# A two-layer graph network on one core: in layer 0, one of five one-hots shared by VectorE and ScalarE, and ScalarE's unpacking moved behind its first one-hot

## The chip, the cores and the metric

The kernel runs on one core of a Trainium2 chip. The metric is the device time of one execution in microseconds (us), as the median of several runs.

## What is computed

A graph has 3125 nodes with 48 features and 103125 edges, sorted by their target `dst`. Two layers follow each other. Layer 0 sums messages, layer 1 takes their maximum.

```python
def _L0_gnn_ref(node_feat, edge_feat, src, dst, eps):
    m = jax.nn.relu(node_feat[src] + edge_feat)
    neigh = jax.ops.segment_sum(m, dst, num_segments=N_NODES)
    return (1.0 + eps[0]) * node_feat + neigh

def _L1_gnn_ref(h, theta_w, theta_b, phi_w, phi_b, src, dst):
    phi_all = h @ phi_w.T + phi_b
    diff = h[dst] - h[src]
    e = diff @ theta_w.T + theta_b + phi_all[src]
    out = jax.ops.segment_max(e, dst, num_segments=N_NODES)
    return jnp.where(jnp.isneginf(out), 0.0, out)

h = jnp.maximum(_layernorm(x, axis=-1), 0.0)
x = x + _L0_gnn_ref(h, edge_attr_48, src, dst, L0_gnn_eps)
h = jnp.maximum(_layernorm(x, axis=-1), 0.0)
x = x + _L1_gnn_ref(h, theta_w, theta_b, phi_w, phi_b, src, dst)
```

## The kernel before

Each of the 128 partitions holds a run of 806 consecutive edges. They are worked through in 26 chunks of 31 edges per partition (`T`), in layer 0 and then again in layer 1. For every edge a row of a node table (the source node's features) has to be fetched, and this is shared by two ways.

**Gathers.** 15 of the 31 edges (`G`) are fetched from the table in HBM by GpSimd's indirect DMAs, one instruction for 128 rows (L496), into `gat` (layer 0) or `attr` (layer 1). Two buffers alternate; chunk k may be gathered when chunk k - 2 has been added (`added`, L484). In the last chunk of layer 0 two more edges go this way.

**Matmuls with one-hots.** The other 16 edges (`Q`) are fetched by TensorE. The table is cut into 25 tiles of 128 nodes, taken as 5 slices h = 0 to 4 of 5 tiles each. A key of each edge, broadcast to all partitions in `keyraw`, is compared with the partition's number plus 128 h. The result is the one-hot of slice h, 128 x 2052 elements. VectorE makes one in a single comparison (L912, `onehot_of`). ScalarE makes one in two steps: `find_gap` (L578) writes the distance into `gap`, and `close_gap` (L583) writes max(0, 1 - distance). There is one `gap` buffer. TensorE multiplies each one-hot by the table's five tiles in two parts (L1252): per chunk 4 groups of 4 edges, in each group 5 slices of 8 matmuls, 160 in all. Ahead of the first group it waits for the one-hot of each slice in the order of `ORDER[L]`, whose entries are (slice, VectorE pieces wanted, ScalarE pieces wanted).

**Pieces.** `DVE_PIECES[L]` and `ACT_PIECES[L]` list what each engine makes for a chunk, as (slice, first half, last half). (2, 0, 1) is the first half of slice 2's one-hot, (2, 1, 2) the second. `DN` and `AN` are the counts, by which semaphores are counted on all engines.

**VectorE** (`chunk`, L1033) does in a turn for chunk k: a one-hot of chunk k + 1, pick 0, the scan of chunk k - 1 (three instructions, L919), pick 1, a one-hot, pick 2, a one-hot, in layer 0 the add of the gathered rows (`add_gathered`, L989), pick 3. A pick (L962, L975) chooses the right tile's product for 4 edges and waits for TensorE's group. After pick 3 and the add, `summed` lets ScalarE write the message (`fill_msg`, L628).

**ScalarE** (`chunk`, L638) makes its pieces for chunk k + 1 and does `take_scanned` for chunk k: `unpack` the last scan's result (L618), `spread_keep` (L622), and in layer 0 `lift_attr` (L636, which the add waits for) and the first `count_row` (L566, L568). Then it waits for `summed`, writes the message, copies a mask (L547) and does the second `count_row`. Two row-finding matmuls per chunk (L1232) wait for these counts, as their PSUM bank is single. In layer 0 `take_scanned` stands behind the first `find_gap`; in layer 1 it stands behind the second.

**SP** waits for both engines' pieces and loads the next keys, waits for the unpacking and stores the chunk's 744 KB, and in layer 0 waits for the message and loads the attributes of the chunk after the next.

The order on each engine is written out by hand in these functions; only the even and odd chunks of the middle run in a hardware loop. Behind layer 0 come the lookup of each node's last edge (GpSimd, L537), the second layer norm and the table of layer 1.

Of the kernel before, what the change touches and what calls it, by code (L numbers as in the profile page):

```python
# [19 lines left out]
def gnn_two_layer_kernel(nc, x, src, src_cols, dst, edge_attr, eps, theta_t, theta_b, phi_t, phi_b, out):  # L20
# [36 lines left out]
    def wide(L, m):  # L57

        return int(L == 1 and m % 4 == 3)

    DVE_PIECES = [[(h, 0, 2) for h in range(3)], [(0, 0, 2), (1, 0, 2), (2, 0, 1)]]
    ACT_PIECES = [[(h, 0, 2) for h in range(3, 5)], [(3, 0, 2), (4, 0, 2), (2, 1, 2)]]
    DN, AN = ([len(p) for p in pieces] for pieces in (DVE_PIECES, ACT_PIECES))

    ORDER = [[(0, 1, 0), (1, 2, 0), (2, 3, 0), (3, 3, 1), (4, 3, 2)], [(0, 1, 0), (1, 2, 0), (3, 2, 1), (4, 2, 2), (2, 3, 3)]]

    FT = 16
    NF = D // FT  # L70
# [28 lines left out]
    with ExitStack() as ctx:  # L99
# [443 lines left out]
        def _(act):  # L543
# [14 lines left out]
            def cast_part(L, g, n, tile, a, b):  # L558
                if n:
                    act.wait_ge(rest_ready[L][n - 1], g + 1)  # L560
                nc.scalar.copy(of_tiles(n, a, b), flat_tiles(tile if n == 0 else atab, a, b)).then_inc(part_cast[L][n], 1)  # L561
# [12 lines left out]
            def find_gap(L, n, s, r, w, piece):  # L574

                h, half0, half1 = piece
                act.wait_ge(key_in[L][s], 16 * (r + 1))
                nc.scalar.activation(gap_of(w, half0, half1), keys_of(s, w, half0, half1), ACT.Abs, bias=below[:, h:h + 1]  # L578
                                     ).then_inc(gap_made, 1)
                act.wait_ge(gap_made, n + 1)  # L580
# [17 lines left out]
            for g in range(2):  # L598
                act.wait_ge(table_ready[0], g + 1)
                cast_part(0, g, 0, hid, *FIRST[g])  # L600
            find_gap(0, 0, 0, 0, 0, ACT_PIECES[0][0])
            for g in range(2):
                cast_part(0, g, 1, hid, *FIRST[g])
            close_gap(0, 0, 0, ACT_PIECES[0][0])
            for n, piece in enumerate(ACT_PIECES[0][1:]):
                act.wait_ge(onehot_act[0], n + 1)
# [31 lines left out]
            def chunk(L, k, m, i, r, nexts, first=False):  # L638

                s, w = m % 2, wide(L, m + 1)
                pieces = ACT_PIECES[L]
                n = AN[0] * CHUNKS * L + AN[L] * (k + 1)
                act.wait_ge(onehot_act[L], AN[L] * (k + 1))
                find_gap(L, n, 1 - s, r + s, w, pieces[0])

                def take_scanned():
                    if not first:
                        unpack(L, NF * k, 1 - s, r + s - 1, state[1 - s])  # L650
                    spread_keep(L, k, keep)
                    if L == 0:
                        lift_attr(k, s, r)
                    if L == 0 and not first:
                        count_row(k - 1, 0)

                if L == 0:
                    take_scanned()

                if not first:  # L660
                    act.wait_ge(groups_done[L], NS * k)
                close_gap(L, 1 - s, w, pieces[0])
                for j, piece in enumerate(pieces[1:]):
                    act.wait_ge(onehot_act[L], AN[L] * (k + 1) + j + 1)
                    find_gap(L, n + j + 1, 1 - s, r + s, w, piece)
                    if L == 1 and j == 0:

                        take_scanned()
                    close_gap(L, 1 - s, w, piece)
                if L == 0 and first:  # L670
                    select_rows(0, 1)
                if L == 0:

                    act.wait_ge(summed, k + 1)
                else:
                    act.wait_ge(gathered[1][s], 16 * brought(i, m))
                fill_msg(L, msgs[L][s], s, (0, Q + wide(1, m))[L])
                if L == 1:
                    act.wait_ge(psum_read[1], NS * (k + 1) + 2)
                if nexts:  # L680
                    load_mine(L, k + 2, s)
                if L == 0 and not first:
                    count_row(k - 1, 1)
                if L == 0 and first:
                    select_rows(1, BLOCKS)
# [85 lines left out]
            chunks(0)  # L771
            for n, piece in enumerate(ACT_PIECES[1]):
                find_gap(1, AN[0] * CHUNKS + n, 0, 0, 0, piece)
# [62 lines left out]
        def _(dve):  # L836
# [70 lines left out]
            def onehot_of(L, k, s, r, n, w=0):  # L907


                dve.wait_ge(key_in[L][s], 16 * (r + 1))  # L910
                h, half0, half1 = DVE_PIECES[L][n]
                nc.vector.tensor_scalar(piece_of(s, w, DVE_PIECES[L][n]), keys_of(s, w, half0, half1), level[:, h:h + 1], None,  # L912
                                        ALU.is_equal).then_inc(onehot_dve[L], 1)
# [311 lines left out]
        def _(pe):  # L1225
# [8 lines left out]
            def gather_chunk(L, k, m, first=False, blocks=BLOCKS, looks=(1, NS - 1), end=Q):  # L1234
# [4 lines left out]
                for j in list(range(NS - 1)) + [EXTRA_SUB] * w + [NS - 1]:  # L1239
                    qs = [Q] if j == EXTRA_SUB else range(SUB * j, min(SUB * (j + 1), end))  # L1240
                    if j < EXTRA_SUB:
                        pe.wait_ge(psum_read[L], NS * k + j + 1)
                    for n_group, (h, by_dve, by_act) in enumerate(ORDER[L]):
                        if j == 0 and by_dve:
# [109 lines left out]
```

## Time and profile before

| | |
|---|---|
| median of 3 runs | 1091.74 us (1091.05 to 1091.99) |
| profiled execution, its own time | 1091.57 us |
| profiled execution, span from first to last instruction | 1089.8 us |
| layer 0's gathers on GpSimd, first to last start | 17.8 to 506.7 us |
| layer 1's gathers on GpSimd, first to last start | 559.8 to 1042.3 us |

The times of rows are microseconds from the start of the span. A duration is that of the engine; "idle before" is the time in which the engine did nothing ahead of an instruction, with what ended that time. "issue" there means that the engine waited for nothing that the profile shows. L12 is line 12 of the kernel.

### The profile page before, as it was taken

What the parts mean: (1) busy time and instruction counts of PE and PEld (TensorE: products, weight loads), DVE (VectorE), ACT (ScalarE), POOL (GpSimd) and SP (SyncE); (2) the same over time, 40 slices, a digit from 0 to 9 for tenths busy, and PEclk for the clock granted to TensorE, in tenths of its full rate; (3) what the DMA queues carried; (4) which work ended last, traced back from release to release, by engine and by line L of the source; (5) the groups of instructions that cost most, each with busy time, mean ns of one, the idle gap of its engine ahead of it and who ended that gap; (6) DMA issues with size and microseconds to landing.
All of it is one profiled execution on the core that took longest, in us unless ns stands there. A gap on an engine that the chain in (4) does not pass through costs nothing. (4 is left out here: it accounts for less than half of the span.)

```text
span 1089.8 us, 22791 instructions
## 1 busy us (share of the span) xinstructions
PE 997.2 (92%) x8600; PEld 986.5 (91%) x8600; DVE 934.3 (86%) x1442; ACT 833.7 (76%) x695; POOL 797.9 (73%) x858
## 2 busy tenths in 40 slices
PE   3989999999999999995779999999999999999940
PEld 3989999999999999994679999999999999999940
DVE  9989999999999999997758888888889888888752
ACT  6898889888888988887465887888787878788610
POOL 6777777777777777775747777777777777777755
PEclk9999999999999999998569999999999999999955
DMA  7344444444434344442122333333333332323222
GB/s 212 75 124 141 126 138 129 132 134 117 147 99 155 107 144 121 142 123 90 27 48 75 82 97 88 98 84 95 86 96 86 95 88 68 114 67 96 76 46 34
DMA packets 73346, 111.70 MB, mean 102 GB/s; under 512 B 29214, under 2 KB 62814, under 8 KB 73308
## 3 DMA queue, kind: packets, MB, share of 16 engines
q1 hardware_dynamic: 46620, 90.83, 23.9%
q0 software_dynamic: 26688, 20.40, 13.2%
q8 instruction: 19, 0.31, 0.1%
q14 instruction: 19, 0.16, 0.0%
HBM read 69.52 MB, written 41.65 MB: 102 GB/s over the span
## 5 line engine op out<-in xcount | busy, mean ns | idle before, releaser
L1252 PE MATMUL banks<-parts,onehot 128*128 128x240 f32 x8340 | 953.8, 276 | 25.3 <-ACT parts L561 19.7
L1252 PEld LDWEIGHTS banks<-parts,onehot 128*128 128x128 f32 x8340 | 948.0, 190 | 28.0 <-ACT parts L561 19.9
L496 POOL DMA_INDIRECT gat<-table_d,src_i x392 | 370.7, 946 | 125.8 <-issue 119.1
L496 POOL DMA_INDIRECT attr<-table_d,src_i x386 | 366.0, 948 | 127.7 <-issue 117.3
L912 DVE TENSOR_SCALAR onehot<-keyraw,level 128x2052 fp32r<-128x2052 f16 (+1 forms) x156 | 328.7, 2108 | 9.1 <-DVE attr L975 6.6
L962 DVE COPY_PREDICATED banks<-mine,banks 128x192 f32<-128x192 uint8 (+2 forms) x642 | 268.6, 418 | 75.1 <-PE banks L1252 52.2
L578 ACT ACTIVATE gap<-keyraw,below 128x1026 f16<-128x1026 f16 (+2 forms) x130 | 240.2, 1847 | 3.6 <-DVE same L1017 0.4
L583 ACT ACTIVATE onehot<-gap 128x1026 fp32r<-128x1026 f16 (+2 forms) x130 | 228.7, 1759 | 2.9
L618 ACT COPY rows<-state 128x1488 f32<-128x1488 f32 x50 | 149.1, 2982 | 70.3 <-DVE state L919 64.5
L628 ACT ACTIVATE msg<-attr 128x1488 f32<-128x1488 f32 (+1 forms) x38 | 94.4, 2485 | 53.3 <-DMA attr<-table_d,src_i 46.2
L919 DVE TENSOR_TENSOR_SCAN state<-banks,msg 128x512 f32<-128x512 f32 x114 | 131.2, 1206 | 1.3
L537 POOL DMA_INDIRECT val<-scan_d,end_i x50 | 48.2, 964 | 28.2 <-issue 21.5
L628 ACT ACTIVATE rowsel<-attr 128x720 f32<-128x720 f32 (+1 forms) x12 | 17.9, 1495 | 35.6 <-DMA attr<-table_d,src_i 35.6
L919 DVE TENSOR_TENSOR_SCAN state<-banks,rowsel 128x512 f32<-128x512 f32 x36 | 41.4, 1206 | 0.4
L975 DVE TENSOR_TENSOR attr<-banks,attr 128x192 f32<-128x192 f32 x104 | 37.0, 356 | 3.6
L989 DVE TENSOR_TENSOR attr<-banks,gat 128x720 f32<-128x720 f32 (+2 forms) x27 | 23.7, 876 | 9.3 <-DMA gat<-table_d,src_i 8.8
L568 ACT ACTIVATE signed<-banks,node 128x403 bf16<-128x403 f32 x50 | 30.0, 601 | 0.9 <-PE banks L1232 0.9
L622 ACT ACTIVATE banks<-same 128x496 f32 (+2 forms) x52 | 30.5, 587 | 0.1
L978 DVE COPY rowsel<-banks 128x192 f32<-128x192 f32 (+2 forms) x58 | 28.3, 488 | 2.0
L978 DVE COPY msg<-banks 128x192 f32<-128x192 f32 x52 | 26.9, 516 | 1.8
L1286 PE MATMUL banks<-carry,fixsel 128*128 128x49 f32 x100 | 21.8, 414 | 0.6 <-DVE carry L1162 0.6
L1286 PEld LDWEIGHTS banks<-carry,fixsel 128*128 128x128 f32 x100 | 21.5, 332 | 0.9 <-DVE carry L1162 0.9
(154 smaller groups left out, 263.4 us busy)
## 6 DMA issues: line engine op xcount, KB each, us to landing
scan_d<-rows SPq DMA_DIRECT2D x50, 744.0 KB, 3.4
keyraw<-key_d SPq DMA_DIRECT2D x46, 513.0 KB
attr<-in_edge_attr_dram SPq DMA_DIRECT2D x24, 744.0 KB, 4.5
gat<-table_d,src_i POOLq DMA_INDIRECT x392, 2.5
attr<-table_d,src_i POOLq DMA_INDIRECT x386, 2.5
keyraw<-key_d SPq DMA_DIRECT2D x6, 544.5 KB
scan_d<-rows SPq DMA_DIRECT2D x2, 600.0 KB, 2.9
val<-scan_d,end_i POOLq DMA_INDIRECT x50, 2.4
```

The source lines that it names most:

```text
L496: nc.gpsimd.indirect_dma_start(out=place, out_offset=None, in_=table_d[L].ap(), in_offset=bass.IndirectOffsetOnAxis(ap=src_i[:, of:of + 1] ...
L537: nc.gpsimd.indirect_dma_start(out=val[:, a, :], out_offset=None, in_=scan_d[L].ap(), in_offset=bass.IndirectOffsetOnAxis(ap=end_i[:, a:a ...
L578: nc.scalar.activation(gap_of(w, half0, half1), keys_of(s, w, half0, half1), ACT.Abs, bias=below[:, h:h + 1]).then_inc(gap_made, 1)
L583: nc.scalar.activation(piece_of(s, w, piece), gap_of(w, *piece[1:]), ACT.Relu, bias=1.0, scale=-1.0).then_inc(onehot_act[L], 1)
L618: nc.scalar.copy(rows[s][:, t0:t1, :], tile[:, :, 1:t1 - t0 + 1].rearrange("p f t -> p t f")).then_inc(unpacked[L], 1)
L628: nc.scalar.activation(to[:, :, t0 + 1:T + 1].rearrange("p f t -> p t f"), attr[s][:, t0:T, :], ACT.Relu if L == 0 else ACT.Copy).then_inc ...
L912: nc.vector.tensor_scalar(piece_of(s, w, DVE_PIECES[L][n]), keys_of(s, w, half0, half1), level[:, h:h + 1], None, ALU.is_equal).then_inc(o ...
L919: nc.vector.tensor_tensor_scan(to[:, n * w:(n + 1) * w], keep_part, msg_part[:, n * w:(n + 1) * w], 0.0, *scan_ops(L)).then_inc(scanned[L], 1)
L962: return nc.vector.copy_predicated(to, mine[s][:, bit, q0:q0 + n].unsqueeze(2).to_broadcast([P, n, width * D]), ps[:, 0:n, a * D:b * D])
L978: turned = nc.vector.tensor_copy(to, ps[:, 0:n, 0:D])
L1252: last_one = nc.tensor.matmul(place, onehots(s, w)[:, h, q * P:(q + 1) * P], parts[:, n, h:A:H, :], start=(n_group == 0 and o % 2 == 0 and ...
L1286: last_one = nc.tensor.matmul(banks[:, bank, o:o + D + 1], fixsel[:, a * P:(a + 1) * P], carry[:], start=True, stop=True)
```

## The change

In layer 0 the table of pieces, the order of slices and the place of `take_scanned` become what they are in layer 1.

```diff
-    DVE_PIECES = [[(h, 0, 2) for h in range(3)], [(0, 0, 2), (1, 0, 2), (2, 0, 1)]]
-    ACT_PIECES = [[(h, 0, 2) for h in range(3, 5)], [(3, 0, 2), (4, 0, 2), (2, 1, 2)]]
+    DVE_PIECES = [[(0, 0, 2), (1, 0, 2), (2, 0, 1)]] * 2
+    ACT_PIECES = [[(3, 0, 2), (4, 0, 2), (2, 1, 2)]] * 2
     DN, AN = ([len(p) for p in pieces] for pieces in (DVE_PIECES, ACT_PIECES))
 
-    ORDER = [[(0, 1, 0), (1, 2, 0), (2, 3, 0), (3, 3, 1), (4, 3, 2)], [(0, 1, 0), (1, 2, 0), (3, 2, 1), (4, 2, 2), (2, 3, 3)]]
+    ORDER = [[(0, 1, 0), (1, 2, 0), (3, 2, 1), (4, 2, 2), (2, 3, 3)]] * 2
...
-                if L == 0:
-                    take_scanned()
 
                 if not first:
                     act.wait_ge(groups_done[L], NS * k)
@@
                     find_gap(L, n + j + 1, 1 - s, r + s, w, piece)
-                    if L == 1 and j == 0:
+                    if j == 0:
 
                         take_scanned()
                     close_gap(L, 1 - s, w, piece)
```

ScalarE in layer 0, one turn (chunk 23, the first behind the loop), before. L578 is a gap, L583 a one-hot, L618 the unpacking, L636 the lift, L568 the sign of a row count, L628 the message.

```order
L578 ACTIVATE gap<-keyraw,below 128x2052
L618 COPY rows<-state 128x1488
L622 ACTIVATE banks<-same 128x16x31
L636 COPY banks<-attr 128x720
L566 COPY rowno<-banks 128x1
L568 ACTIVATE signed,signs<-banks,node 128x403
L583 ACTIVATE onehot<-gap 128x2052
L578 ACTIVATE gap<-keyraw,below 128x2052
L583 ACTIVATE onehot<-gap 128x2052
L628 ACTIVATE msg<-attr 128x31x48
```

The same turn with the change; the lines of the program are two less behind the moved call.

```order
L578 ACTIVATE gap<-keyraw,below 128x2052
L583 ACTIVATE onehot<-gap 128x2052
L578 ACTIVATE gap<-keyraw,below 128x2052
L618 COPY rows<-state 128x1488
L622 ACTIVATE banks<-same 128x16x31
L636 COPY banks<-attr 128x720
L566 COPY rowno<-banks 128x1
L568 ACTIVATE signed,signs<-banks,node 128x403
L583 ACTIVATE onehot<-gap 128x2052
L578 ACTIVATE gap<-keyraw,below 128x1026
L583 ACTIVATE onehot<-gap 128x3x342
L628 ACTIVATE msg<-attr 128x31x48
```

A one-hot and a gap have moved ahead of the unpacking, and a gap and a one-hot of half the size stand ahead of the message.

VectorE in layer 0, the second half of a turn (chunk 1), before. L912 is a one-hot, L962 and L975 are a pick, L989 is the add of the gathered rows.

```order
L912 TENSOR_SCALAR onehot<-keyraw,level 128x2052
L962 COPY_PREDICATED banks<-mine,banks 128x4x96
L962 COPY_PREDICATED banks<-mine,banks 128x4x48 x2
L975 TENSOR_TENSOR attr<-banks,attr 128x192
L912 TENSOR_SCALAR onehot<-keyraw,level 128x2052
L989 TENSOR_TENSOR attr<-banks,gat 128x720
```

The same with the change:

```order
L910 TENSOR_SCALAR onehot<-keyraw,level 128x2052
L960 COPY_PREDICATED banks<-mine,banks 128x4x96
L960 COPY_PREDICATED banks<-mine,banks 128x4x48 x2
L973 TENSOR_TENSOR attr<-banks,attr 128x192
L910 TENSOR_SCALAR onehot<-keyraw,level 128x3x342
L987 TENSOR_TENSOR attr<-banks,gat 128x720
```

Nothing has moved there; the one-hot ahead of the add has half the size.

## Rows read from the trace of the kernel before

**Rows 1.** The page: busy us, share of the span and instructions of each engine.
```profile
PE 997.2 (92%) x8600; PEld 986.5 (91%) x8600; DVE 934.3 (86%) x1442; ACT 833.7 (76%) x695; POOL 797.9 (73%) x858
```

**Rows 2.** The page's groups, the gathers: busy, mean ns | idle before, releaser.
```profile
L496 POOL DMA_INDIRECT gat<-table_d,src_i x392 | 370.7, 946 | 125.8 <-issue 119.1
L496 POOL DMA_INDIRECT attr<-table_d,src_i x386 | 366.0, 948 | 127.7 <-issue 117.3
```

**Rows 3.** One line's instructions, L496: duration ns min/median/max, first and last start.
```profile
L496 POOL DMA_INDIRECT gat<-table_d,src_i x392: 940/944/1219, 17.8 to 506.7; - x196
...
DMA to landing us min/median/max: 2.4/2.5/3.5
```

**Rows 4.** Timeline of TensorE: start, us, instruction [idle before].
```profile
57.93 0.33 PE L1232 MATMUL banks<-dst_c,rowsel 128*128 128x403 f16 x1 [1.13 <-ACT signed L568]
...
63.72 5.62 PE L1252 MATMUL banks<-parts,onehot 128*128 128x240 f32 x48 [1.84 <-ACT onehot L583]
...
402.63 0.33 PE L1232 MATMUL banks<-dst_c,rowsel 128*128 128x403 f16 x1
...
420.96 0.33 PE L1232 MATMUL banks<-dst_c,rowsel 128*128 128x403 f16 x1
```

**Rows 5.** The waits of the whole span: us in total, times, longest.
```profile
PE banks L1252 <- ACT onehot L583: 4.8, 8, 1.8
```

**Rows 6.** Timeline of VectorE, the end of layer 0.
```profile
506.89 0.26 DVE L975 TENSOR_TENSOR attr<-banks,attr 128x96 f32<-128x96 f32 x1
509.24 0.46 DVE L989 TENSOR_TENSOR attr<-banks,gat 128x288 f32<-128x288 f32 x1 [2.09 <-DMA gat<-table_d,src_i]
```

**Rows 7.** Groups by form, VectorE's one-hots, 60 to 460 us and 620 to 1000 us.
```profile
L912 DVE TENSOR_SCALAR onehot<-keyraw,level 128x2052 fp32r<-128x2052 f16 x64 | 150.0, 2344 | 8.0 <-DVE attr L975 6.6
...
L912 DVE TENSOR_SCALAR onehot<-keyraw,level 128x1026 fp32r<-128x1026 f16 x15 | 13.6, 904 | 0.0
```

**Rows 8.** Timeline of VectorE, the adds of chunks 2 and 12.
```profile
79.25 0.91 DVE L989 TENSOR_TENSOR attr<-banks,gat 128x720 f32<-128x720 f32 x1 [0.96 <-DMA gat<-table_d,src_i]
...
263.31 0.91 DVE L989 TENSOR_TENSOR attr<-banks,gat 128x720 f32<-128x720 f32 x1 [0.74 <-DMA gat<-table_d,src_i]
```

**Rows 9.** Timeline of ScalarE, a turn of layer 0 and parts of the last turn.
```profile
250.53 1.99 ACT L578 ACTIVATE gap<-keyraw,below 128x2052 f16<-128x2052 f16 x1
254.79 3.00 ACT L618 COPY rows<-state 128x1488 f32<-128x1488 f32 x1 [2.26 <-DVE state L919]
...
265.96 3.01 ACT L628 ACTIVATE msg<-attr 128x1488 f32<-128x1488 f32 x1 [0.54 <-DVEq L995]
...
269.43 2.00 ACT L578 ACTIVATE gap<-keyraw,below 128x2052 f16<-128x2052 f16 x1
...
475.31 2.01 ACT L578 ACTIVATE gap<-keyraw,below 128x2052 f16<-128x2052 f16 x1
...
488.34 1.92 ACT L583 ACTIVATE onehot<-gap 128x2052 fp32r<-128x2052 f16 x1
```

**Rows 10.** Timeline of ScalarE, a turn of layer 1.
```profile
768.63 1.93 ACT L583 ACTIVATE onehot<-gap 128x2052 fp32r<-128x2052 f16 x1
...
772.62 2.98 ACT L618 COPY rows<-state 128x1488 f32<-128x1488 f32 x1
...
777.97 1.15 ACT L578 ACTIVATE gap<-keyraw,below 128x1026 f16<-128x1026 f16 x1
779.15 1.06 ACT L583 ACTIVATE onehot<-gap 128x1026 fp32r<-128x1026 f16 x1
```

**Rows 11.** Timeline of GpSimd, the last gather of chunk 2.
```profile
73.42 0.94 POOL L496 DMA_INDIRECT gat<-table_d,src_i  x1 [0.30 <-issue]
```

**Rows 12.** Timeline of SP's queue, the store in the last but one turn.
```profile
482.64 0.36 SPq L379 DMA_DIRECT2D scan_d<-rows  x1
```

**Rows 13.** Timeline of ScalarE, the beginning of layer 0.
```profile
41.20 3.02 ACT L628 ACTIVATE msg<-attr 128x1488 f32<-128x1488 f32 x1 [3.01 <-DVEq L995]
...
50.78 2.01 ACT L578 ACTIVATE gap<-keyraw,below 128x2052 f16<-128x2052 f16 x1 [0.35 <-ACT rowsel L699]
```

## The prediction

> **What bounds the kernel now.** The page's busy shares come first. TensorE is busy 92% of the span, VectorE 86%, ScalarE 76% and GpSimd 73% [rows 1]. This seems to say that TensorE sets the pace and that GpSimd has a quarter of its time free.
>
> The second view is the one of GpSimd's gathers. Layer 0 has 392 of them: 15 for each of 26 chunks, and 2 extra. The mean gather is shown as 946 ns, and ahead of the 391 after the first stand 119.1 us of "issue", 0.305 us each [rows 2]. GpSimd waited for no semaphore between them; its idle share is the cost of issuing. The first starts at 17.8, the last at 506.7 [rows 3]: 488.9 / 391 = 1.250 us apart, so 15 take 18.76 us.
>
> The third view is TensorE's timeline. From one row-finding matmul to the same one a chunk later it needs 18.33 us without a stall (402.63 to 420.96) [rows 4]. That is 0.43 us less than GpSimd's 18.76. TensorE can't use this lead: the waits show 8 stalls on ScalarE's one-hot, 4.8 us together, after which it runs in step with the gathers [rows 5].
>
> The fourth view is the end of layer 0 on VectorE. Its last pick ends at 507.15; then it is idle 2.09 us until the last gather has landed, and adds it at 509.24 [rows 6], 2.5 us after that gather's start, which is the median landing [rows 3]. So the end of layer 0 is the start of the gathers, 391 pitches and one landing, and the other engines are about 2.1 us early there. Everything later hangs behind it, and its code stays the same.
>
> **The change part by part.** *VectorE.* Its third one-hot of a chunk takes 2.344 us in full, and 0.904 us as a half in layer 1 [rows 7]. That frees 1.44 us in each of 26 chunks, 37 us. VectorE waits last for the gather (0.74 us before 263.31) [rows 8], and there the freed time becomes a longer wait for the same landing, some 0.7 + 1.4 = 2.1 us in a late chunk. The ends are 0, and a gain of the 4.8 us of stalls if no landing mattered. I take 0, by the 2.09 us at the end of the layer, which is the place that decides.
>
> *ScalarE.* From the first gap of one turn to that of the next are 269.43 - 250.53 = 18.90 us, of which 2.26 and 0.54 are idle: 16.10 of work [rows 9]. The half piece adds 1.18 for the gap and 1.06 for the one-hot, as layer 1 shows it [rows 10]. That makes 18.34, or 18.3 where the next operation overlaps. It is level with TensorE's 18.33 and 0.4 below GpSimd's 18.76, a thin cover. At the end of the layer I take 0; when this cover is gone is worked out as the second rival.
>
> *The order on TensorE.* Slices 3 and 4 come third and fourth and slice 2 last, which now needs both engines. Its last half stands ready once a turn's work is done but for the message, the mask copy and the sign (265.96 to 269.43, 3.47 us): 16.10 - 3.47 + 2.24 = 14.9 us after the turn's start. In the last turn that is 475.31 + 14.9 = 490.2; today slice 4, then the last, is ready at 488.34 + 1.92 = 490.3 [rows 9]. TensorE waits for the same moment. Taken: 0.
>
> *Unpacking moved back.* Unpacking, spread, lift and row count now stand behind one more one-hot and one more gap, 4.0 us (768.63 to 772.62) [rows 10]. In late chunks 2.3 us of it is idle time today, the wait for the scan [rows 9]. So unpacking starts some 6.0 us after the turn's start, at 481.3, and SP's store of 744 KB goes out 3.0 later, at 484.3 instead of 482.64 [rows 12]. The last gather of that chunk starts 17 pitches before 506.7, at 485.4; the store was 2.8 us ahead of it and will be 1.1 ahead. A gather lands 2.4 to 3.5 us after its start [rows 3]. One add came 5.83 us after its chunk's last gather began (79.25 against 73.42) [rows 8, 11]. So a landing may be late by nothing, by 1.0, or by 3.3 us at most, and 2.1 of it are free at the end: 0 to 1.2 us. I take 0, by the landings, which are the nearer row, since the late add may have had another cause. SP's later issues behind that store (a key and the attributes of the chunk after the next) stay a chunk ahead of their use.
>
> *The beginning.* Two half pieces, 4.5 us, come ahead of ScalarE's first message, and fill the 3.0 us in which it idles before 41.20. The next turn starts at 50.78 + 1.5 = 52.3 instead of 50.78 [rows 13]. TensorE was let go at 57.93 by that turn's sign, 7.15 us after its start [rows 4]. Now it is let go at 52.3 + 7.15 + 4.0 = 63.4. The last piece of the turn is ready at 52.3 + 14.9 = 67.2, and TensorE's fifth slice starts at about 67.3, not at 63.72 [rows 4]: 3.6 us late. The same slice of the last chunk is 23 chunks on, 67.3 + 23 x 18.33 = 488.9, and is held today until 490.3 [rows 9]. So the loss is made good with 1.4 us to spare, and 2.1 more at the end. The ends are 0 and 3.6; taken: 0.
>
> *GpSimd.* Its queue holds nothing new. It may run until the buffer's last add is due: chunk 14's gathers start at 17.8 + 210 x 1.250 = 280.3 and need chunk 12's add, finished at 264.2 [rows 8]. With 16 us of slack an add that is 4 us later changes nothing. As to its pitch, the gathers take 946 ns on average in layer 0 and 948 in layer 1, where VectorE has the half piece already [rows 2]. By this row VectorE's lighter work brings 0.
>
> The Trainium skill (SBUF — State Buffer, section SBUF: two separate sides) says that a VectorE operation in a two-port mode locks GpSimd out, so that it can't write its descriptors. By that rule less work on VectorE can quicken the gathers, and the sum would be the third rival's; these rows speak against it.
>
> **The sum.** It is 0 in each part. The profiled execution took 1091.57 us (span 1089.8), 0.17 below the median of the runs, 1091.74. The forecast is **1091.7 us**. A measurement of this kernel can tell about 0.2%, 2.2 us, from no change.
>
> **The rivals.**
> *1. TensorE is the bound, and its stalls go away: faster.* For it speak its 92% and the 4.8 us of waits for ScalarE's one-hot [rows 1, 5]. Without them: 1091.7 - 4.8 = 1086.9. Against it speaks the wait of 2.09 us for the last landing, when TensorE and VectorE are through [rows 6]. Chance 3%.
>
> *2. ScalarE becomes the bound of layer 0: slower.* Its turns run from 52.3 to the last at 475.31, 23 of them: 18.39 us each, or 18.48 with the 2.1 us at the end. From there on each 0.1 us costs 2.3 us. For it: 18.3 of work is only 0.2 below, and any wait for a scan, a sum or a row comes on top. Against it: unpacking will be reached at 250.53 + 6.0 = 256.5, and the scan that it waits for is there at 254.79 [rows 9]; and the half piece was measured. At 18.7 the time is 1091.7 + 23 x 0.22 = 1096.8. Chance 7%.
>
> *3. The gathers are quickened: faster.* The shortest took 940 ns, the mean 946 [rows 2, 3]. If all that difference came from VectorE and went, 392 x 6 ns = 2.4 us are gained: 1089.3. Chance 1%, as layer 1 shows no such gain.
>
> *4. The landing is late.* The store meets the last gathers, and the layer ends up to 1.2 us later: 1092.9. Chance 12%; still within 0.2%.
>
> That the change does not do what it says is excluded by the order of the instructions, which has the half piece in every chunk on both engines.
>
> **How the numbers follow.** The forecast has 77%. With rival 4 that is 89%, of which I give 1% to "slower" for a late landing on a slow run. Same 0.88, slower 0.07 + 0.01, faster 0.03 + 0.01. Below, the range takes the 0.7 us by which the lowest run lies under the median, and as much again for the start, where single gathers took up to 1.219 us [rows 3]. Above, it holds rival 4 and 1 us of rival 2: **1090.4 to 1093.9**.
>
> **What would show it.** If the steps are right, the gathers run from 17.8 to 506.7 with only "issue" ahead of them, and layer 1's first gather starts where it did. ScalarE's busy time in layer 0 is up by 26 x 2.2 = 57 us, and VectorE's down by 37. VectorE waits about 2 us for the landing in each late chunk. TensorE stalls some 5 us before the row matmul near 63 and has made it good by the last chunk. The forecast is wrong if VectorE's wait ahead of the layer's last add is gone while the last gather starts at 506.7: rival 2 or 4 has then decided. It is wrong too if the gathers' pitch is not 1.25 us.

## The result, and the profile after

The change is slower by 0.22%: median 1094.05 us (1092.96 to 1094.73, 8 runs) against 1091.61 us (1091.05 to 1092.51, 8 runs) of the kernel before on the same chip, ratio 1.0022 with a 95% interval of 1.0014 to 1.0031, some 2.4 us. The forecast was 1091.7. There are two profiles of each kernel. The first of the change took 1092.96 us, its fastest execution; the second, "the change again", took 1094.26 us. Those of the kernel before took 1091.57 and 1091.50 us, the second called "before again".

The page of the change, busy shares, and the two groups of gathers, which answer to [rows 1, 2]:

```profile
PE 1000.3 (92%) x8600; PEld 990.6 (91%) x8600; DVE 903.8 (83%) x1442; ACT 889.1 (81%) x747; POOL 798.6 (73%) x858
...
L496 POOL DMA_INDIRECT gat<-table_d,src_i x392 | 371.1, 947 | 126.4 <-issue 119.1
L496 POOL DMA_INDIRECT attr<-table_d,src_i x386 | 366.3, 949 | 127.0 <-issue 117.3
```

VectorE has lost 30.5 us of work and ScalarE has gained 55.4; 37 and 57 were worked out ahead. GpSimd still waits for nothing but issue, and its gathers are 0.4 us longer in sum. One line's instructions, L496, for the places of the first and last start [rows 3]:

```profile
L496 POOL DMA_INDIRECT gat<-table_d,src_i x392: 940/944/1142, 17.8 to 507.1; - x196
L496 POOL DMA_INDIRECT attr<-table_d,src_i x386: 940/944/1267, 561.1 to 1043.7; - x193
```

Layer 0's last gather starts at 507.1 instead of 506.7, layer 1's first at 561.1 instead of 559.8. In the change again layer 1's first starts at 562.5, in before again at 559.6. So the time goes in layer 0 and at its end: 1.3 us in one pair of profiles, 2.9 in the other. VectorE's end of layer 0 in the change, answering to [rows 6], with the last but one add (489.86) ahead:

```profile
489.86 0.91 DVE L987 TENSOR_TENSOR attr<-banks,gat 128x720 f32<-128x720 f32 x1 [2.30 <-DMA gat<-table_d,src_i]
...
508.83 0.26 DVE L973 TENSOR_TENSOR attr<-banks,attr 128x96 f32<-128x96 f32 x1
509.97 0.46 DVE L987 TENSOR_TENSOR attr<-banks,gat 128x288 f32<-128x288 f32 x1 [0.89 <-DMA gat<-table_d,src_i]
```

And in the change again:

```profile
489.97 0.91 DVE L987 TENSOR_TENSOR attr<-banks,gat 128x720 f32<-128x720 f32 x1 [1.88 <-DMA gat<-table_d,src_i]
...
510.53 0.26 DVE L973 TENSOR_TENSOR attr<-banks,attr 128x96 f32<-128x96 f32 x1
511.00 0.46 DVE L987 TENSOR_TENSOR attr<-banks,gat 128x288 f32<-128x288 f32 x1 [0.21 <-DVE attr L973]
```

The 2.09 us of waiting for the last landing are down to 0.89, and to nothing in the slower execution: there the last pick decides, and the last add comes 1.8 us later than at 509.24. This is nearly the sign that the prediction named for being wrong; the last gather, which it had put at 506.7, starts at 507.1 and 507.2. What made the last chunk late is seen on three engines. GpSimd's last gather of chunk 24 (the last but one), and SP's queue, in the change:

```profile
485.92 0.94 POOL L496 DMA_INDIRECT gat<-table_d,src_i  x1 [0.30 <-issue]
```

```profile
486.23 0.36 SPq L379 DMA_DIRECT2D scan_d<-rows  x1
```

The store of 744 KB is issued 0.3 us behind that gather, where it was issued at 482.64 [rows 12], 2.8 us ahead of it. The add that waits for that gather comes at 489.86, 3.94 us after its start (4.03 in the change again, 2.50 in both profiles of before). ScalarE's message behind the add, in the kernel before and in the change:

```profile
490.59 2.77 ACT L628 ACTIVATE msg<-attr 128x1488 f32<-128x1488 f32 x1 [0.33 <-DVEq L995]
```

```profile
492.50 2.79 ACT L628 ACTIVATE msg<-attr 128x1488 f32<-128x1488 f32 x1 [0.37 <-DVEq L993]
```

It is 1.9 us late. TensorE in the last chunk, in the kernel before and then in the change again:

```profile
493.96 0.16 PE L1231 MATMUL banks<-pidx_h,rowsel 128*128 128x1 f16 x1 [2.43 <-ACT signed L568]
493.99 0.33 PE L1232 MATMUL banks<-dst_c,rowsel 128*128 128x403 f16 x1
494.01 9.28 PE L1252 MATMUL banks<-parts,onehot 128*128 128x240 f32 x80
```

```profile
495.99 0.16 PE L1229 MATMUL banks<-pidx_h,rowsel 128*128 128x1 f16 x1 [2.46 <-ACT signed L568]
496.01 0.33 PE L1230 MATMUL banks<-dst_c,rowsel 128*128 128x403 f16 x1
496.04 10.90 PE L1250 MATMUL banks<-parts,onehot 128*128 128x240 f32 x80
```

TensorE is held by ScalarE's sign for 2.46 us, hardly longer than before, but 2.0 us later. Its next 80 matmuls take 10.90 us; they took 9.28 in the kernel before, and 9.30 in the change's first profile. The clock, by windows of the change again (columns: window, its length, busy time and count of the engines, PEclk, DMA share, GB/s):

```profile
494.00:498.00 4.00, 2.01 (x14) 2.04 (x15) 3.86 (x8) 1.97 (x4) 3.09 (x4) 0.86 0.45 133
498.00:500.00 2.00, 2.00 (x11) 2.00 (x11) 1.15 (x2) 0.81 (x1) 1.39 (x3) 0.50 0.11 21
500.00:502.00 2.00, 2.00 (x19) 2.00 (x18) 0.00 (x0) 2.00 (x2) 1.57 (x2) 0.93 0.17 25
```

Behind the pause the granted clock falls to half, 1.2 of 2.4 GHz, until 500, and the 1.6 us are lost there. So three things stand in a row: a late landing, a late message, and, in one of the change's two profiles, a half clock.

A fourth stands behind the last add. VectorE's last copy, SP's last two stores, and, for the change, a line of the DMA view from 512 to 518 us; first the kernel before, then the change:

```profile
512.98 0.56 DVE L1105 COPY rows<-state 128x400 f32<-128x400 f32 x1
513.63 1.49 SPq L379 DMA_DIRECT2D scan_d<-rows  x2
```

```profile
513.72 0.55 DVE L1103 COPY rows<-state 128x400 f32<-128x400 f32 x1
514.75 1.10 SPq L379 DMA_DIRECT2D scan_d<-rows  x2
...
q14 instruction: 1, 0.01, 0.5%
```

The first store follows the end of the copy by 0.09 us before and by 0.48 in the change, and the two stores land after 3.1 and 2.7 us instead of 2.9 and 2.1. From the scan's start behind the last add to the first lookup are 7.84 us before (509.85 to 517.69) and 8.42 in the change (510.59 to 519.01). The view calls q14 the instruction queue; its one transfer, of 0.01 MB, lies beside these stores in the change and not before.

### The profile page after: what moved, and what is told of

Read it like the earlier page. It is cut to its first block and busy times, and to the rows that moved or that the text cites. A ratio compares the mean times of both kernels' runs of the same rounds, so it can differ in the third digit from the quotient of the medians.

```text
span 1091.1 us, 22888 instructions
## 1 busy us (share of the span) xinstructions
PE 1000.3 (92%) x8600; PEld 990.6 (91%) x8600; DVE 903.8 (83%) x1442; ACT 889.1 (81%) x747; POOL 798.6 (73%) x858
## 5 line engine op out<-in xcount | busy, mean ns | idle before, releaser
L1250 PE MATMUL banks<-parts,onehot 128*128 128x240 f32 x8340 | 956.9, 277 | 21.4 <-ACT parts L561 19.7
L1250 PEld LDWEIGHTS banks<-parts,onehot 128*128 128x128 f32 x8340 | 952.0, 191 | 22.9 <-ACT parts L561 19.9
L496 POOL DMA_INDIRECT gat<-table_d,src_i x392 | 371.1, 947 | 126.4 <-issue 119.1
L496 POOL DMA_INDIRECT attr<-table_d,src_i x386 | 366.3, 949 | 127.0 <-issue 117.3
L910 DVE TENSOR_SCALAR onehot<-keyraw,level 128x2052 fp32r<-128x2052 f16 (+1 forms) x156 | 293.5, 1882 | 8.8 <-DVE attr L973 6.7
L578 ACT ACTIVATE gap<-keyraw,below 128x2052 f16<-128x2052 f16 (+1 forms) x156 | 270.1, 1731 | 3.7 <-ACT rowsel L697 0.3
L583 ACT ACTIVATE onehot<-gap 128x2052 fp32r<-128x2052 f16 (+1 forms) x156 | 256.3, 1643 | 5.6
L618 ACT COPY rows<-state 128x1488 f32<-128x1488 f32 x50 | 149.0, 2981 | 14.3 <-DVE state L917 10.4
L628 ACT ACTIVATE msg<-attr 128x1488 f32<-128x1488 f32 (+1 forms) x38 | 94.0, 2474 | 52.5 <-DMA attr<-table_d,src_i 50.5
L628 ACT ACTIVATE rowsel<-attr 128x720 f32<-128x720 f32 (+1 forms) x12 | 17.9, 1496 | 35.8 <-DMA attr<-table_d,src_i 35.8
L568 ACT ACTIVATE signed<-banks,node 128x403 bf16<-128x403 f32 x50 | 30.0, 601 | 0.8 <-PE banks L1230 0.8
```

The source lines that it names most:

```text
L496: nc.gpsimd.indirect_dma_start(out=place, out_offset=None, in_=table_d[L].ap(), in_offset=bass.IndirectOffsetOnAxis(ap=src_i[:, of:of + 1] ...
L583: nc.scalar.activation(piece_of(s, w, piece), gap_of(w, *piece[1:]), ACT.Relu, bias=1.0, scale=-1.0).then_inc(onehot_act[L], 1)
L618: nc.scalar.copy(rows[s][:, t0:t1, :], tile[:, :, 1:t1 - t0 + 1].rearrange("p f t -> p t f")).then_inc(unpacked[L], 1)
L628: nc.scalar.activation(to[:, :, t0 + 1:T + 1].rearrange("p f t -> p t f"), attr[s][:, t0:T, :], ACT.Relu if L == 0 else ACT.Copy).then_inc ...
L1250: last_one = nc.tensor.matmul(place, onehots(s, w)[:, h, q * P:(q + 1) * P], parts[:, n, h:A:H, :], start=(n_group == 0 and o % 2 == 0 and ...
```

## The experiments

Times are medians in us; ratios are to the kernel before, run beside each kernel on the same chip. Medians of different rows are partly of different chips, so kernels are compared by their ratios. "Gathers" is the busy sum of layer 0's 392 gathers, 370.7 in both profiles of before.

| kernel | time | ratio, 95% interval | gathers |
|---|---|---|---|
| order_only | 1092.83 | 1.0009 (1.0000 to 1.0018) | 370.4 |
| halves_only | 1126.62 | 1.0321 (1.0307 to 1.0335) | 371.6 |
| first_full | 1093.57 | 1.0020 (1.0011 to 1.0029) | 371.9 |
| late_store | 1093.39 | 1.0017 (1.0008 to 1.0026) | 371.7 |
| two_halves | 1093.91 | 1.0016 (1.0007 to 1.0025) | 373.5 |
| two_halves_again | 1093.70 | 1.0018 (1.0009 to 1.0028) | 372.5 |
| count_first | 1094.52 | 1.0024 (1.0015 to 1.0034) | 371.8 |
| look_later | 1093.30 | 1.0010 (1.0001 to 1.0019) | 371.5 |
| look_and_store | 1092.57 | 1.0006 (0.9997 to 1.0015) | 371.8 |
| order_look | 1091.73 | 0.9996 (0.9987 to 1.0005) | 370.8 |
| look_before | 1091.55 | 0.9997 (0.9988 to 1.0006) | 370.7 |
| slow_half | 1109.07 | 1.0153 (1.0139 to 1.0167) | 389.7 |
| slow_halves | 1111.71 | 1.0182 (1.0168 to 1.0196) | 390.4 |
| strided_half | 1107.93 | 1.0138 (1.0122 to 1.0153) | 386.4 |
| strided_halves | 1124.41 | 1.0289 (1.0275 to 1.0303) | 401.9 |

**The change in two parts.** order_only is the kernel before with `take_scanned` moved as in the change; halves_only is the change with it left at its old place.

```diff
-                if L == 0:
-                    take_scanned()
...
-                    if L == 1 and j == 0:
+                    if j == 0:
```

> The unpacking is moved as in the change, but VectorE keeps all of slice 2. Theory A (a late start of TensorE, 6 us at chunk 2, is made good by only 0.4 us a chunk because ScalarE's turn has 18.3 us of work): here a turn has 16.1 us of work, the start is late by about 2 us, all of it is made good by chunk 10, and the time is that of before, 1091.6. Theory B (the store of 744 KB, now sent 3 us later in a turn, meets a chunk's last gathers and makes them land late): the store is as late as in the change, landings near the end are late by 1 to 1.5 us, and the time is 1092.5 to 1094. Theory C (scattered long gathers, 0.4 us in all, are chance): no difference to before.

> The halves as in the change, the unpacking in its old place. ScalarE then waits in each turn for the scan and has the last half behind it. From the scan's end to the last half ready are 12.9 us, then 0.9 for TensorE's slice, 1.7 for the pick and 3.6 for the scan: a ring of 19.2 us a chunk, above the 18.76 of the gathers. All theories of the change expect this to be slower, by 20 x 0.45, about 9 us: 1101. If it is within 2 us of before, the ring is not closed and my picture of ScalarE's turn is wrong.

order_only costs 1.0 us by its ratio, with an interval that begins at nothing. In its profile the gathers are as before (last start 506.3), but chunk 24's landing takes 3.81 us, the message comes at 491.55 instead of 490.59, the 80 matmuls of the last chunk take 10.91, and VectorE's last add does not wait for its landing. halves_only is far above what was expected: with the unpacking in its old place and more work behind it, the turn scan, unpacking, one-hots, picks, scan no longer fits, and GpSimd waits as well, 23.9 us in all for VectorE's adds, though its gathers themselves hardly grew. The move is what makes the halving affordable at all.

**The late start.** first_full lets VectorE make all of slice 2 for the first two chunks; ScalarE's share of it is left out there.

```diff
...
+                if L == 0 and n == 2 and isinstance(k, int) and k < FULL_SLICES:
+                    half1 = 2
```

> The change, but for chunks 0 and 1 of layer 0 VectorE makes all of slice 2 and ScalarE nothing of it. ScalarE's second turn then begins 2 to 3 us earlier. Theory A: TensorE's lateness at chunk 2 falls from 6 to about 2 us, it is made good by about chunk 15, and the time falls back to 1091.6 to 1092.3. Theory B: the same late store from then on, and the time stays near 1094, or above 1093.

The time is that of the change, but the late start was hardly taken away. TensorE's row matmul that the kernel before does at 69.23 comes 5.7 us later here, 6.2 in the change and 5.0 in the change again. TensorE stood still for 4.84 us ahead of 63.68, and its next 80 matmuls took 11.27 us. So this run doesn't decide about the late start. The change's own two profiles say a little more: their starts differ by 1.2 us, and yet the row matmul of the last chunk is let go at 495.88 and 495.99. A much earlier start was not tried.

**The late landing.** late_store holds SP's store of chunk 23 until chunk 24's last add.

```diff
+                    if L == 0 and k == CHUNKS - 2:
+                        sp.wait_ge(added, k + 1)
```

> The change, but SP sends the store of chunk 23's rows only after chunk 24's add, so that no store runs beside the last gathers of chunk 24. Theory B: that chunk's landing is 2.5 us after its last gather (not 3.9), everything behind it 1.4 us earlier, and the time 0.7 to 1.4 us below the change: 1092.6 to 1093.3. Theory A: the same time as the change, 1094, since ScalarE comes to its message at the same moment.

The landing is back at 2.53 us. So the store was what made it late. But the message begins at 492.68, as in the change, and without a wait, as ScalarE's turn began late, at 477.86. The store of the chunk before was not held: chunk 23's landing still took 4.10 us, and its add came at 471.78 instead of 469.23. So the late landing was taken out of one chunk alone. TensorE still pauses, the clock still halves, and 0.5 us is won. A kernel that holds the store in every late chunk was not made.

Such landings are the rule in the late chunks. In the change again they take 4.0 us in each chunk from 21 to 24, in the change's first profile in chunk 24 alone.

**The pause of TensorE.** count_first does turn 24's second row count ahead of its message, not behind it.

```diff
+                    if isinstance(k, int) and k == CHUNKS - 2:
+                        count_row(k - 1, 1)
...
```

> The change, with ScalarE's second row count of turn 24 done ahead of its message and not behind it, so that TensorE does not wait some 4 us for it inside the last chunk. Theory D (after that wait TensorE's granted clock falls to half within the last chunk in most executions, the last picks are then later than the last landing, and so the layer ends later): no stretch at half clock near 505 us, VectorE waits for the landing ahead of the last add by over 1.5 us again, and the time falls by 1 to 1.5 us, to 1092.5 to 1093. If D is wrong: 1094 as with the change. Under theory C2 alone the remaining 0.4 to 1.2 us stay.

It moved the pause: none near 496 and no half clock behind it, but 2.26 us at 505.75, where the next sign stands behind the unpacking. The last pick is through at 509.76, 1.0 us ahead of the change again, and VectorE then waits 1.63 us ahead of the last add, as was expected. But that add comes at 511.38, 3.54 us after its gather's start where before has 2.56, and the time is that of the change. Why it is so late isn't shown. change_again and before_again are the second profiles used above.

> The change once more, for a second profile. Theory D: if the time is 1093.5 or more, the trace has a stretch at half clock within 500 to 515 us and the last add waits for VectorE or hardly for the landing. Theory C2: 8 to 14 long gathers between 40 and 507 us, each beside a half one-hot. Theory A (the late start alone): the same as the first profile.

> The kernel before once more, for a second profile. Theory C2: no gather between 40 and 507 us with a pitch over 1.3 us, 391 pitches in 488.7 to 489.1 us. Theory D: no stretch at half clock between 60 and 500 us; if its time is over 1092.5, one within 500 to 515 us.

look_later sets the row matmuls at the two places of the last chunk one group of 40 matmuls later each, so that TensorE has 40 more to do before it needs ScalarE's sign. look_and_store adds late_store's wait; order_look and look_before have the same edit on order_only and on the kernel before.

```diff
-                gather_chunk(L, CHUNKS - 1, 1, looks=(0, 2), end=Q - EXTRA)
+                gather_chunk(L, CHUNKS - 1, 1, looks=(1, 3), end=Q - EXTRA)
```

> The change, with TensorE's two row matmuls of layer 0's last chunk set behind its second and fourth slice instead of its first and third, so that TensorE is not stopped at 493.6 by ScalarE's sign of the turn before. Theory 1 (the end of layer 0 is late because the last picks wait for TensorE, paused 2.0 to 2.6 us there and then, in most profiles, at half clock for 3.4 us): the 2.2 us pause goes, no half clock follows in the last chunk, the last pick ends near 507 to 508 instead of 510.8 (the change's second profile), VectorE waits 1 us or more for the last landing (group DMA), and what is left against the kernel before is the gathers' own 0.4 to 1.2 us: 1092.0 to 1092.8, some 1.5 below the change. Rival (the last landing itself bounds, and the pause is cover): the change's time, 1093.5 to 1094.3.

> The same, and SP's store of chunk 23's rows held until chunk 24's last add. Theory 1 with the late landing as a separate cost: chunk 24's landing at 2.5 us instead of 4.0 and no pause in the last chunk; since ScalarE's message (492.6) bounds the last scan anyway, as late_store showed, little is added to what look_later gives: 1091.9 to 1092.8. Rival (landing and pause each cost, and add): 0.5 us or more below look_later.

> The kernel before with the unpacking moved (as order_only) and the later row matmuls in the last chunk. Theory 1: order_only's whole cost of 1.0 us is the end of layer 0, as its VectorE has no half one-hots and its gathers keep their pitch (issue span 488.7, as before): the time of the kernel before, 1091.4 to 1092.0, last landing waited for again. Rival (the cost lies in ScalarE's order elsewhere, or in the store beside the landing): 1092.4 or more.

> The kernel before with the later row matmuls alone. There VectorE waits 2.09 us for the last landing, so a TensorE that is done 2.2 us sooner lengthens that wait and nothing else: within 0.3 us of the kernel before. Rival (the pause also costs elsewhere): 0.5 us or more faster.

TensorE, then VectorE, at the end of layer 0 in look_later:

```profile
488.83 9.47 PE L1250 MATMUL banks<-parts,onehot 128*128 128x240 f32 x80
498.14 0.18 PE L1229 MATMUL banks<-pidx_h,rowsel 128*128 128x1 f16 x1
```

```profile
506.78 0.26 DVE L973 TENSOR_TENSOR attr<-banks,attr 128x96 f32<-128x96 f32 x1
509.81 0.46 DVE L987 TENSOR_TENSOR attr<-banks,gat 128x288 f32<-128x288 f32 x1 [2.78 <-DMA gat<-table_d,src_i]
```

No pause, no half clock in the last chunk, and the landing is waited for again, 2.78 us. The cost is 1.1 us where the change has 2.4, by ratios whose intervals just overlap (1.0001 to 1.0019 and 1.0014 to 1.0031). With the store held as well it is 0.6; this step is not told apart from nothing, and in the profiles it is no earlier last add (510.15 against 509.81). On order_only the edit brings back the time of the kernel before, though chunk 24's landing still takes 3.76 us. So, as far as these ratios tell (1.0009 and 0.9996, with intervals that overlap), all that the moved unpacking cost was the end of layer 0. On the kernel before it does nothing but lengthen the wait for the landing from 2.09 to 4.30 us: a pause under a longer wait is free.

**The gathers.** What is left are 0.6 us in look_and_store, with an interval that includes nothing, and its gathers are 1.1 us longer. two_halves has the kernel before with VectorE's slice 2 made as two halves; nothing goes to ScalarE or moves.

```diff
-    DVE_PIECES = [[(h, 0, 2) for h in range(3)], [(0, 0, 2), (1, 0, 2), (2, 0, 1)]]
+    DVE_PIECES = [[(0, 0, 2), (1, 0, 2), (2, 0, 1), (2, 1, 2)], [(0, 0, 2), (1, 0, 2), (2, 0, 1)]]
...
```

> The kernel before, with VectorE making slice 2 of layer 0 as two half pieces in place of one full one, and nothing else changed: ScalarE, the order of slices and the unpacking are as before. Theory C2 (a half one-hot on VectorE, 0.90 us for half of 2.34, holds up a gather that GpSimd is just issuing by about 0.1 us; all long gathers of layer 0 in the change but those of its first 10 us stand beside a half one-hot or the operation next to it): two halves a chunk give 15 to 25 gathers with a pitch over 1.27 us in place of none, the 391 pitches take 490.5 to 491.5 us in place of 488.9, and the time is up by 1 to 2 us, 1092.6 to 1093.6, though VectorE has 0.5 us less to do in each chunk. Chance theory: 488.9 within 0.3 and the time of before.

> two_halves once more, on the same chip as slow_halves, for their comparison: 1093.5 to 1094.3, issue span 491 to 492, some 20 pitches over 1.27 us after the beginning, nearly each with a 128x1026 one-hot that begins up to 0.5 us before or after the gather.

It costs 1.7 and 2.0 us, with 2.8 and 1.8 us more in the gathers, though its landing of chunk 24 is in time (2.64 and 2.53 us). A part of the time is its last chunk, where the 80 matmuls again take 10.90 us. How a half meets a gather, GpSimd and VectorE in the change:

```profile
99.45 0.94 POOL L496 DMA_INDIRECT gat<-table_d,src_i  x1 [0.30 <-issue]
100.69 1.11 POOL L496 DMA_INDIRECT gat<-table_d,src_i  x1 [0.30 <-issue]
```

```profile
100.42 0.92 DVE L910 TENSOR_SCALAR onehot<-keyraw,level 128x1026 fp32r<-128x1026 f16 x1
```

The gather beside the half takes 1.11 us instead of 0.94. From 30 us on, layer 0 has no gather that starts over 1.3 us ahead of the next in the two profiles of before. It has 4 and 5 in those of the change, 8 in look_and_store, and 13 and 10 in those of two_halves, and all of them lie beside such a half. The whole one-hots, 2.34 us each, lengthen none. Layer 1, which had the half all along, has 9 and 6 such gathers in the two profiles of before, again each beside a half. Four kernels make the half in another form: slow_half and slow_halves (look_and_store and two_halves) by a comparison of two tensors, strided_half and strided_halves with the rows innermost.

```diff
...
+                    nc.vector.tensor_tensor(piece_of(s, w, DVE_PIECES[L][n]), cut,
+                                            level[:, h:h + 1].unsqueeze(2).to_broadcast(list(cut.shape)),
+                                            ALU.is_equal).then_inc(onehot_dve[L], 1)
```

```diff
+                if L == 0 and (half0, half1) != (0, 2):
+                    to, cut = (v.rearrange("p r c -> p c r") for v in (to, cut))
...
```

> As two_halves (the kernel before, with VectorE's third one-hot made as two half pieces), with layer 0's half pieces made by a comparison of two tensors (the level spread over the columns) instead of by a comparison of a tensor with a column of levels. Theory C (a half piece holds up a gather because it runs in the fast form, 0.90 us for 1026 columns where a whole slice takes 2.34 for 2052): the half then takes 1.07 us or more (1026 columns at the rate of the whole slice, 1.14 us per 1000), no gather of layer 0 is longer than 1.27 us beside one, the span of the gathers' issue falls from 491.7 to 488.9 to 489.3, and the time is that of the kernel before, 1091.5 to 1092.4. Rival (any short piece of VectorE at that place holds up a gather, or the form stays fast): issue span 491 or more with some 20 long pitches, 1093.5 or more.

> As look_and_store (the change, later row matmuls in the last chunk, chunk 23's store held until chunk 24's last add), with layer 0's half pieces made by the comparison of two tensors. Theory C: the 0.6 us that look_and_store keeps over the kernel before are the held-up gathers, so issue span 488.9 to 489.2 instead of 490.0 and 1091.7 to 1092.2. Rival (they come from elsewhere): 1092.5 or more, with the issue span unchanged.

> As two_halves, with layer 0's half pieces made by the same comparison with a column of levels, but walked with the three rows of a piece innermost, so that neighbouring elements lie 684 apart. The comparison of two tensors (slow_halves) lengthened every gather it met, by 0.7 us, though it ran slower (1.22 us), so speed alone isn't what holds up a gather. Theory C2 (it is which of the SBUF ports the form takes; a form that takes one element at a time from one port takes none of GpSimd's): a half in 1.1 to 1.3 us, no pitch over 1.27 us beside it, issue span 488.9 to 489.3, time 1091.5 to 1092.5. Rival (any one-hot of half a slice holds up a gather): issue span 491 or more, 1093.5 or more.

> As look_and_store, with layer 0's half pieces walked in the same way. Theory C2: issue span 488.9 to 489.2 instead of 490.0, and 1091.6 to 1092.2, the kernel before within what can be told. Rival: 1092.5 or more, issue span 490.

All four expectations fell. The half took 1.22 to 1.26 us on average, slower than 0.92, and held the gathers far more. GpSimd and VectorE in slow_half:

```profile
484.49 1.67 POOL L498 DMA_INDIRECT gat<-table_d,src_i  x1 [0.31 <-issue]
```

```profile
484.13 1.22 DVE L914 TENSOR_TENSOR onehot<-keyraw,level 128x1026 fp32r<-128x1026 f16 x1
```

and in strided_half:

```profile
481.48 1.57 POOL L498 DMA_INDIRECT gat<-table_d,src_i  x1 [0.30 <-issue]
```

```profile
481.15 1.23 DVE L915 TENSOR_SCALAR onehot<-keyraw,level 128x1026 fp32r<-128x1026 f16 x1
```

A gather takes 1.67 and 1.57 us. In sum the gathers are longer by 19.0 us in slow_half (0.73 for each of 26 halves), 15.7 in strided_half (0.60), 31.2 in strided_halves (0.60 for each of 52) and 19.7 in slow_halves; the times are up by 16.7, 15.1, 31.6 and 19.9 (the ratio's excess times 1091.7). So time on GpSimd in layer 0 is time of the kernel, nearly one for one, and the form of a VectorE instruction can put it there. My reason, the speed of the half, is refuted.

The Trainium skill (SBUF — State Buffer, section SBUF: two separate sides) says that VectorE takes the port pair that it shares with GpSimd for a whole instruction in a two-port mode, or, against a GpSimd operation that reads SBUF, with two inputs in SBUF. By that rule slow_half's comparison of two tensors is to hold the gathers, as they read their indices (`src_i`) from SBUF, and it does, by 0.73 us each. For the strided form, one input without neighbouring elements, I had expected no hold at all and measured 0.60. So that expectation is refuted too. Which property of the half is to blame, and why the whole slice holds none, stays open.

## Why the prediction was wrong

*What bounds the kernel before: right.* Layer 0 is gathers, one landing and a lead of 2.1 us; slow_half to strided_halves show the gathers' side of it, look_before the lead.

*Unpacking moved back: the step that failed.* "I take 0, by the landings", with 0 to 1.2 us as its ends. Three parts of it were off. The store was put 1.1 us ahead of the last gather and went out 0.3 behind it: the last turn began at 477.20, not at 475.31, so its unpacking at 483.22 instead of 481.3. Chunk 24's landing was late by 1.4 to 1.5 us, in both profiles. And it was priced against the 2.1 us ahead of the last add, as if it were the last chunk's landing. It is the one before, and behind its add stand the message (1.9 us later), the scan, and the sign that lets TensorE go on. In the change again the last pick ends at 510.79, in before again at 506.99: 3.8 us later (2.2 for the message and 1.6 for the clock). Less the lead of 2.03, that leaves the last add 1.8 later, and 2.0 were measured. Rival 4 had the mechanism but not this price. order_only (1.0 us) and order_look (none) show it, and look_later shows 1.3 of the change's 2.4 us.

*GpSimd: the second step that failed.* "By this row VectorE's lighter work brings 0." The row was 946 against 948 ns, read as no gain. It held a loss that was already there: 2 ns x 392 = 0.8 us, in a layer whose long gathers all lie beside its halves. The change's two profiles show 0.4 and 0.6 us in layer 0, look_and_store 1.1. Rival 3 had this mechanism with the wrong sign.

*ScalarE's turn: right in size.* 18.34 us were worked out. Two turns of ScalarE in the change start with these gaps:

```profile
458.93 1.99 ACT L578 ACTIVATE gap<-keyraw,below 128x2052 f16<-128x2052 f16 x1
...
477.20 1.99 ACT L578 ACTIVATE gap<-keyraw,below 128x2052 f16<-128x2052 f16 x1
```

18.27 us apart, with no idle time between. Rival 2 did not come, as no turn took longer than a chunk of gathers. But ScalarE ended the layer without a lead: late_store's message waits for nothing and is 2.1 us late. I had treated the cover as something that holds or breaks, and did not say what a ScalarE that is just level does to the last turn.

*The beginning: right in kind, but sized too small, and not made good in time.* TensorE in the change, answering to [rows 4]:

```profile
64.08 0.49 PE L1230 MATMUL banks<-dst_c,rowsel 128*128 128x403 f16 x1 [4.34 <-ACT signed L568]
64.22 11.30 PE L1250 MATMUL banks<-parts,onehot 128*128 128x240 f32 x80
```

It was let go at 64.08 (63.4 was predicted), but behind the pause of 4.34 us the granted clock was half (0.50 from 64 to 68 us), and the next 80 matmuls took 11.30 us. The next row matmul stood at 75.40 instead of 69.23, 6.2 us late where 3.6 was worked out. The pace was as predicted, 18.3 us a chunk against the 18.76 of the gathers, but the prediction had only 1.4 us to spare beyond its 3.6. With 6.2 the last half one-hot of the last chunk is late by its own sum, and so it was: it was ready at 492.13, and slice 4 in the kernel before at 490.26. ScalarE's first wait for VectorE's sum behind 100 us is the one of 0.37 ahead of 492.50. In the change again the start was 5.0 us late; ScalarE waited for the sum from 436 us on, and there the landings of chunks 21 to 24 were late. What the late start costs by itself is not shown.

*VectorE.* "Waits about 2 us for the landing in each late chunk" did not hold: in the change's first profile it waits 0.2 to 0.7 us for ScalarE's lift in chunks 13 to 22, and for the landing only in chunks 23 and 24. In the change again it waits 1.8 to 2.8 us for it from chunk 21 on, but for a landing that is itself 1.5 us late.

*Behind the last add: not foreseen.* "Everything later hangs behind it, and its code stays the same" was said of the end of layer 0. From the scan's start to the first lookup are 7.84 to 7.89 us in 13 profiles, and 8.39 to 8.55 in the six of the change, the change again, first_full, count_first, look_later and halves_only. In these six and no other, an instruction transfer lies beside the last two stores, and SP issues the first of them 0.47 to 0.48 us after VectorE's copy, elsewhere 0.09 to 0.11. They are the kernels that have the change's pieces on ScalarE and hold no store. That is 0.6 to 0.7 us of the change's cost. Why the transfer falls there in these programs was not tried. In the change again the scan also waits 0.28 us for ScalarE's last message. Up to the first lookup the change's two profiles are thus 1.3 and 3.0 us late: 0.5 and 0.7 by the last gather's start, 0.3 and 1.3 more at the last add, 0.6 and 1.0 behind it.

## What to carry to other kernels

Where an engine works without a wait and its idle time is all issue, its share of busy time says nothing: GpSimd's 73% is a full engine here, and whatever lengthens its instructions lengthens the kernel by as much. A lead of a few microseconds at the end of a stage covers one loss and not a chain: follow what is moved through the last two rounds by themselves, and count with a stretch of TensorE at half clock behind a pause: in the last chunk, with pauses of 2.0 to 2.6 us, it came in five profiles of nine. And a difference of 2 ns in the mean of some 390 instructions, between a stage that has the new form and one that hasn't, deserves a look at the longest of them: 9 of layer 1's gathers were long, each beside a half, and none of layer 0's.

## What the hardware showed that was not expected

- A half one-hot on VectorE can hold up the gather beside it: 1.05 to 1.15 us instead of 0.94 in the form of this kernel, in 4 to 8 of 26 chunks; 1.57 to 1.67 in two other forms; and not at all for the whole slice of 2052 columns that takes 2.34 us.
- A gather's landing takes 3.8 to 4.1 us instead of 2.5 where a store of 744 KB is issued 0.1 to 0.5 us behind its start (chunk 24 in the change's two profiles, order_only, order_look, look_later), and 2.5 where the store is 2.8 us ahead, held back, or 0.8 us behind (chunk 23 of the change's first profile and chunk 20 of its second).
- Pauses of TensorE of 2.0 to 2.6 us in the last chunk were followed by half the clock in the change again, order_only, late_store and both profiles of two_halves, at 1.6 us each time, and not in the kernel before (2.43 and 2.47 us), the change's first profile (2.25) or first_full (2.46). What decides between them no run here shows.
- SP issues a store 0.09 us after the copy that it waits for, and 0.48 where a transfer of the instruction queue (0.01 MB) lies beside it; the lookup behind it comes 0.6 us later.
